# A GRU scan of 512 steps: TensorE's filling work laid out anew, output products in f16, weights loaded ahead of waits

## The edit

The four weight loads of a step that stand behind waits are issued ahead of them, as a load of its own, and the first product behind the wait uses the weights that are there. The filling is dealt out in single products: per block 96 f16 products of the experts' and shared up-projections, and the halves of the other products, go to other steps and gaps than before. The output product, before 4 f32 products over `halves`, becomes 12 f16 products over the high and low parts of `state`, which is now kept for two blocks of steps; ScalarE scales it and adds the bias, and VectorE adds the residual in one instruction and not in two. VectorE's and ScalarE's filling moves by a step here and there and is partly cut in two. In the set-up, maxima and low parts of the f16 weights are taken at other places, and the f32 scaling of `wq` on GpSimd is replaced by a scale from a sum over TensorE and a split into f16.

```diff
+X_RUN = 4 * KC * len(PARTS)
+Y_RUN = KC * KC * len(PARTS)
...
-        wqh = sb("wqh", [P, KC, D])
+        wqp = sb("wqp", [P, HPARTS, KC, D], F16)
...
-        state = sb("state", [P, KC, B, HPARTS], F16)
+        state = sb("state", [P, 2, STEPS, KC, B, HPARTS], F16)
+        ysb = sb("ysb", [P, KC, TOK])
...
+            def mm_loaded(o, w, x, start, stop):
+                return pe.add_instruction(mybir.InstMatmult(
+                    start_tensor_calc=start, stop_tensor_calc=stop, tile_size=(P, P), tile_position=(0, 0),
+                    bass_skip_group_check=True, ldweights=False, name=nc.get_next_instruction_name(),
+                    engine=mybir.EngineType.PE, ins=[pe.lower_ap(x), pe.lower_ap(w, for_matmul_weights=True)],
+                    outs=[pe.lower_ap(o)]))
...
+            def x_products(m2, par, lo, hi):
+
+                for n in range(lo, hi):
+                    run, at = divmod(n, X_RUN)
+                    c, at = divmod(at, KC * len(PARTS))
+                    k, part = divmod(at, len(PARTS))
+                    wpart, xpart = PARTS[part]
+                    p_, base, done = ((A1, SW1, a1_done), (A3, SW3, a3_done), (E47, RW1 + HS, ex47_done),
+                                      (A1, RW1, ex03_done))[run]
+                    if n == 0:
+                        if m2[1] == 2:
+                            pe.wait_ge(upw_done, 4)
+                        pe.wait_ge(xlo_done, fitted(m2))
+                    if n == 3 * X_RUN:
+                        pe.wait_ge(sa_done, count(m2, 1))
+                    i = mm(p_[:, c * TOK:(c + 1) * TOK], upw[:, wpart, k, base + c * P:base + (c + 1) * P],
+                           x16[:, par, xpart, k], at == 0, at == KC * len(PARTS) - 1)
+                    if n % X_RUN == X_RUN - 1:
+                        i.then_inc(done, 1)
...
-            def y_out(m, par):
-
-                pe.wait_ge(half_done, step_count(m, STEPS - 1) + 1)
-                if m[1] == 0:
-                    pe.wait_ge(split_w, 2)
+            def y_products(m, par, lo, hi):
+
+                if m[1] == 0 and lo == 0:
+                    pe.wait_ge(wq_low, 1)
+                for n in range(lo, hi):
+                    half, at = divmod(n, KC * len(PARTS))
+                    k, part = divmod(at, len(PARTS))
+                    wpart, spart = PARTS[part]
+                    i = mm(y_ps[:, half].rearrange("p (s b) -> p s b", b=B), wqp[:, wpart, k, half * P:(half + 1) * P],
+                           state[:, par, :, k, :, 1 - spart], at == 0, at == KC * len(PARTS) - 1)
+                if hi == Y_RUN:
+                    i.then_inc(y_done, 1)
+
+            def load_first(g, wpart):
+                pe.ldweights(whp[:, wpart, g, 0, 0:P])
+
+            def recur(p_, g, wpart, view, part, last=None, loaded=False):
+
                 for half in range(KC):
...
+                        put = mm_loaded if loaded and half == 0 and k == 0 else mm
+                        i = put(p_[:, half], whp[:, wpart, g, k, half * P:(half + 1) * P], view[:, k, part], False,
                                last is not None)
...
-                parts = state[:].rearrange("p k b a -> p k a b")
-
+                bp, bs = before(par, s)
+                old = state[:, bp, bs]
+                parts = old.rearrange("p k b a -> p k a b")
+
+                load_first(R, 0)
                 pe.wait_ge(st_hi, n)
-                recur(pr, R, 0, parts, 1)
+                recur(pr, R, 0, parts, 1, loaded=True)
                 recur(pr, R, 1, parts, 1)
+                load_first(R, 0)
                 pe.wait_ge(st_low, n)
-                recur(pr, R, 0, parts, 0, r_done)
-                update_gate(par, now).then_inc(z_done, 1)
+                recur(pr, R, 0, parts, 0, r_done, loaded=True)
+                update_gate(par, now, old).then_inc(z_done, 1)
 
             def step_end(m, par, s):
                 n = step_count(m, s)
                 ph = rh_ps[par][:, 1, :, s * B:(s + 1) * B]
+                load_first(H, 0)
                 pe.wait_ge(rh_hi, n)
-                recur(ph, H, 0, rhp, 0)
+                recur(ph, H, 0, rhp, 0, loaded=True)
                 recur(ph, H, 1, rhp, 0)
+                load_first(H, 0)
                 pe.wait_ge(rh_low, n)
-                recur(ph, H, 0, rhp, 1, h_done)
+                recur(ph, H, 0, rhp, 1, h_done, loaded=True)
...
                 m1, m2 = later(m, 1), later(m, 2)
+                q = 1 - par
+                if has_y and s == 0:
+                    y_products(later(m, -1), q, 0, 9)
                 if has_l0:
-                    if s == 0:
-                        if m[1] == 0:
-                            pe.wait_ge(upw_done, 4)
-                        pe.wait_ge(xlo_done, fitted(m2))
-                        up16(A1, SW1, par, (0,))
-                    if s == 1:
-                        up16(A1, SW1, par, (1,))
-                    if s == 7:
-                        up16(E47, RW1, par, (6,))
-                    if s == 8:
-                        up16(E47, RW1, par, (7,), ex47_done)
-                    if s == 9:
-                        pe.wait_ge(sa_done, count(m2, 1))
-                        up16(A1, RW1, par, (0,))
-                    if s == 10:
-                        up16(A1, RW1, par, (1,))
+                    for at, lo, hi in ((1, 11, 20), (7, 64, 73), (10, 77, 86)):
+                        if s == at:
+                            x_products(m2, par, lo, hi)
                     if s == 11:
-                        if m[1] >= 0:
-                            up16_half(A1, RW1, par, 3, 1, ex03_done)
                         if has_router:
                             pe.wait_ge(xpow_done, fitted(later(m, 3)))
                         pe.wait_ge(gs_done, count(m2, 1))
-                        l0_out(0, "s", (0,), start=True)
+                        l0_out(0, "s", (0, 1), start=True)
                     if s == 12:
-                        l0_out(1, "s", (0, 1))
+                        l0_out(1, "s", (1, 2))
                     if s == 13:
-                        l0_out(0, "r", (5, 6))
+                        l0_out(0, "r", (6, 7))
                     if s == 14:
                         l0_out(1, "r", (6, 7))
                         pe.wait_ge(ge03_done, count(m2, 1))
                     if s == 15:
                         l0_out(0, "r", (3,))
                         l0_out(1, "r", (0,))
-                if has_router and s == 4:
-                    scores(later(m, 3), 1 - par)
                 if has_l23:
                     if s == 2:
-                        low_in_rank(x2, u_done)
+                        mid_base(m1, (1,))
                     if s == 3:
                         mid_low(m1)
+                    if s == 4:
+                        up_base(m1, (0,))
                     if s == 5:
                         low_in_rank(g2, v_done)
                     if s == 6:
                         up_low(m1)
-                if m[1] == BLOCKS - 2 and s in (0, 1, 4, 7, 8, 9):
-                    keep_busy(1)
-                if m[1] == BLOCKS - 2 and s >= 10 or m[1] == BLOCKS - 1:
+                    if s == 8:
+                        project_part(q, 3, 5)
+                    if s == 9:
+                        project_part(q, 8, 10)
+                if m[1] == BLOCKS - 2 and s in (1, 7, 10) or m[1] == BLOCKS - 2 and s > 10 or m[1] == BLOCKS - 1 and s > 0:
                     keep_busy(2)
 
             def between_steps(m, par, s, has_y, has_l23, has_l0, has_router):
 
                 m1, m2 = later(m, 1), later(m, 2)
                 q = 1 - par
-                if has_l23:
-                    if s == 1:
-                        mid_base(m1)
-                    if s == 4:
-                        up_base(m1)
-                    if s == 7:
-                        pe.wait_ge(x3_done, count(m1, 1))
-                        pe.wait_ge(seeded, 2 * (m1[1] + 1))
-                        project(q, R, 0)
-                        project(q, R, 1)
-                    if s == 8:
-                        if has_router:
-                            sum_x(later(m, 3))
-                        project(q, Z, 0)
-                        project(q, Z, 1)
-                    if s == 9:
-                        project(q, H, 0)
-                        project(q, H, 1)
                 if has_y and s == 0:
-                    y_out(later(m, -1), q)
+                    y_products(later(m, -1), q, 9, Y_RUN)
                 if has_l0:
-                    if s == 2:
-                        up16(A1, SW1, par, (2, 3), a1_done)
-                    if s == 3:
-                        up16(A3, SW3, par, (0, 1))
-                    if s == 5:
-                        up16(A3, SW3, par, (2, 3), a3_done)
-                    if s == 6:
-                        up16(E47, RW1, par, (4, 5))
-                    if s == 10:
-                        up16(A1, RW1, par, (2,))
```

(149 more changed lines are left out.)

72 lines of the change are left out of this document (29 added, 43 removed).

## The computation

```python
x = x + _L0_cond_ref(x, ...)   # shared MLP (512 wide) + 8 experts of 128, top 2
x = x + _L1_cond_ref(x, ...)   # reduces to a gate per channel
x = x + _L2_cond_ref(x, ...)   # base and rank-8 products, gelu
x = x + _L3_cond_ref(x, ...)   # the GRU:
def step(H, xs):
    xz, xr, xh = xs            # xz = x @ Wxz.T + bxz, and so on
    Z = jax.nn.sigmoid(xz + H @ Whz.T + bhz)
    R = jax.nn.sigmoid(xr + H @ Whr.T + bhr)
    H_tilda = jnp.tanh(xh + R * H @ Whh.T + bhh)
    H_new = Z * H + (1.0 - Z) * H_tilda
    Y = H_new @ Whq.T + bhq
    return (H_new, Y)
```

## The kernel as it stood

| | |
|---|---|
| time before, median of 3 | 1216.37 us (1214.49 to 1218.01) |
| profiled execution | 1215.97 us, span 1214.3 us, granted clock 0.994 |
| TensorE products busy | 1201.2 us (99%), x23454 |
| TensorE weight loads busy | 1120.3 us (92%) |
| VectorE busy | 907.8 us (75%) |
| ScalarE busy | 485.6 us (40%) |
| chain that ended last | PE 95%, sync queue 2%, DMA 1%, VectorE 1% |

### One profiled run, no edit

The page is one execution under the profiler, slowest core; times in us unless marked ns, Lnnn a source line. Parts: engine busy times, 40 slices in busy tenths (PEclk is TensorE's granted clock), DMA queues, the critical chain, the costliest instruction groups (busy, mean ns, idle before and its releaser), DMA issues.

```text
span 1214.3 us, 56407 instructions
## 1 busy us (share of the span) xinstructions
PE 1201.2 (99%) x23454; PEld 1120.3 (92%) x23454; DVE 907.8 (75%) x5907; ACT 485.6 (40%) x2351; POOL 86.7 (7%) x165
## 2 busy tenths in 40 slices
PE   9899999999999999999999999999999999999998
PEld 8689999999999999999999999999999999999975
DVE  6458777777777777777777777777778777777765
ACT  1434444444444444344444444444434444444332
POOL 2100000000000000000000000000000000000000
PEclk9899999999999999999999999999999999999999
DMA  9410011101001111100011100111111011111000
GB/s 348 191 25 19 13 29 30 30 30 29 13 19 30 30 30 30 29 6 27 29 30 30 29 25 8 29 30 29 29 30 22 10 30 29 29 30 25 3 7 11
DMA packets 43297, 44.12 MB, mean 36 GB/s; under 512 B 7433, under 2 KB 39697, under 8 KB 41761
## 3 DMA queue, kind: packets, MB, share of 16 engines
q1 hardware_dynamic: 40720, 39.70, 11.5%
q10 hardware_dynamic: 2256, 0.76, 0.2%
q0 software_dynamic: 64, 0.07, 0.0%
HBM read 35.83 MB, written 4.69 MB: 33 GB/s over the span
## 4 chain that ended last, share of the span: by engine, by line
PE 95%; SPq 2%; DMA 1%; DVE 1%; issue 0%; ACT 0%; DVEq 0%; POOL 0%; POOLq 0%
PE bank L415 46%; PE gate_rh L415 37%; PE gate_z L415 12%; DMA wq<-in_wq 1%; SPq L322 1%; SPq L300 0%; SPq L320 0%; SPq L317 0%; DVE state L1228 0%; ACT rg L860 0%; DVE rhp L1212 0%; SPq L314 0%; ACT hin L860 0%; DVE hist L1230 0%; SPq L310 0%
## 5 line engine op out<-in xcount | busy, mean ns | idle before, releaser
L415 PE MATMUL gate_rh<-state,whp 128*128 128x8 f16 x6144 | 263.0, 167 | 1.8 <-DVE state L1232 0.7
L415 PEld LDWEIGHTS gate_rh<-state,whp 128*128 128x128 f16 x6144 | 233.9, 96 | 30.9 <-DVE state L1228 13.4
L415 PEld LDWEIGHTS gate_rh<-rhp,whp 128*128 128x128 f16 x6144 | 224.6, 96 | 36.6 <-DVE rhp L1212 8.0
L415 PE MATMUL gate_rh<-rhp,whp 128*128 128x8 f16 x6144 | 257.5, 167 | 0.6 <-DVE rhp L1212 0.3
L860 ACT ACTIVATE rg<-gate_rh 128x16 f32<-128x16 f32 x512 | 93.8, 183 | 397.7 <-PE gate_rh L415 397.7
L415 PE MATMUL bank<-x,upw 128*128 128x128 f16 x2880 | 218.6, 218 | 0.0
L415 PE MATMUL gate_z<-state,whp 128*128 128x16 f16 x4096 | 179.8, 176 | 0.0
L860 ACT ACTIVATE zg<-zsum 128x16 f32<-128x16 f32 x512 | 110.5, 216 | 169.6 <-DVE zsum L1217 169.6
L1212 DVE SCALAR_TENSOR_TENSOR rhp<-rg,hist 128x16 f16<-128x16 f32 x512 | 89.7, 175 | 117.6 <-ACT rg L860 101.7
L1228 DVE TENSOR_TENSOR_SCAN state<-zin,hin 128x32 f16<-128x32 f32 x512 | 115.1, 225 | 68.4 <-ACT hin L860 3.5
L415 PE MATMUL bank<-ge,rw 128*128 128x128 f32 x1024 | 165.3, 290 | 0.0
(11 more groups left out here) (189 smaller groups left out, 1602.9 us busy)
## 6 DMA issues: line engine op xcount, KB each, us to landing
gates<-gates_t SPq DMA_DIRECT2D x30, 512.0 KB, 5.4
aw<-in_aw SPq DMA_DIRECT2D x4, 2048.0 KB, 22.7
out<-osb SPq DMA_DIRECT2D x32, 128.0 KB, 3.1
xt<-in_xT SPq DMA_DIRECT2D x30, 128.0 KB, 5.5
rw<-in_rw SPq DMA_DIRECT2D x2, 1024.0 KB, 10.2
sw<-in_sw SPq DMA_DIRECT2D x3, 512.0 KB, 6.6
wh<-in_wh SPq DMA_DIRECT2D x3, 256.0 KB, 11.9
wx<-in_wx SPq DMA_DIRECT2D x3, 256.0 KB, 19.9
```

The lines of the kernel that those rows point to most:

```text
L415: return pe.matmul(o, w, x, start=start, stop=stop, skip_group_check=True)
```

## On the chip

Faster: a run takes 4.0% less time than it did.

| | before | after |
|---|---|---|
| time, median | 1217.0 us (1214.49 to 1218.01, 4 runs) | 1168.16 us (1166.79 to 1168.95, 4 runs) |
| profiled span | 1214.3 us | 1166.2 us |
| first tanh of the reset gate / last one | 67.73 / 1207.93 us | 61.45 / 1159.56 us |
| granted clock | 0.994 | 0.999 |

The ratio is 0.960, 95% interval 0.958 to 0.962: 4% faster. Of the 48.1 us between the spans, 6.3 lie ahead of the first step and 42.1 in the 512 steps.

The account below looks back on a forecast made before the run. The prediction took the recurrence of 512 sequential steps to bound the kernel, with filling overrunning gaps. From 1216 us it took 28 for the layout and 22 for the loads: 1166 us, range 1138 to 1192.

Parts of the forecast that it names:

- the new layout with the f16 output product: TensorE's filling dealt out evenly, output product from 1.02 to 0.68 us a block: 25 to 30 us less, 28 in the sum.
- the loads: Four weight loads a step issued ahead of waits: 20 to 50 us less over 512 steps, counted as only 22.
- set-up within 3 us: Set-up and tail, outside the recurrence's steps: time changes by no more than 3 us, counted as nothing in the sum.
- filled steps would fall to the length of the chain: Mid-kernel steps of 2.225 us fall to the 2.16 us of zeros steps, 0.065 us each: 25 to 30 us less.
- the chain and not the filling would then set the time: In the 512 steps, the chain TensorE, ScalarE, VectorE, read as 2.16 us, bounds filled steps once filling stops overrunning gaps.
- a load of its own could hold back the next: Rival at four waits a step: 25 ns each, 50 us, less the layout's 28: 1238 us; chance of slower 0.05.
- The later x2: In the filling of a block of steps, x2 coming later may cost 0.1 us a block.

## Afterwards

### Why the prediction was right

It said 1166 us, from 1216 less 28 for the new layout with the f16 output product, less 22 for the loads, set-up within 3 us. Measured: 1168.16 us, 0.960 of before. The main cause is the layout of TensorE's filling, 30 of the 48 us. Before, seven of sixteen steps took 2.24 to 2.34 us against about 2.16 in the rest, six of them because 8 f32 records stood in one gap; dealt out in halves, and with the output product in f16, all but two steps come down to 2.12 to 2.16 us. The total was hit in part by luck, since two misses cancelled: 28 + 22 + 0 us were forecast, and about 30 + 12 + 6 measured. Point by point:

- **That filled steps would fall to the length of the chain: right, and sized right.** Without the loads ahead of waits the new kernel takes 34.67 us a block against 35.63, and 0.96 x 31 filled blocks = 30 us; the prediction had 28, from 29 blocks at 1.04 us. Two undoings show the parts. With the f32 groups of the low-rank products and the input projections whole again the kernel took 1199.34 us, 31 us more; four of those five steps were back at 2.30 to 2.32 us, and the fifth at 2.55, for it also had to wait for its input (7 of the 31 us). With the output product back in f32 it took 1178.65 us, 0.34 us more in the one step that holds it. That is more than the layout gained there, 0.15 us, because the new layout has other products in the same gap; so the two undoings, 24 and 10 us, add up to more than the 30, and the f16 form is not worth 10 us of them.
- **That the chain and not the filling would then set the time: right.** With a third of the up-projections' products left out, 1.8 us of TensorE's work a block, the kernel took 1169.63 us, no less. TensorE's 99% busy said nothing of it.
- **Loads ahead of waits, 22 us: the mechanism was right, the term too large, and the waits were partly the wrong ones.** Without the loads it took 1180.71 us, so they give 12.5 us (11 in the kernel before, where they were added alone), 24 ns a step and not 40 to 100. The prediction read idle time of the load side ahead of the first products as waits that bind. But the wait for the low part of the same operand comes next and ends later: with loads ahead of the waits for high parts only the kernel took 1180.32 us, with loads ahead of those for low parts only 1166.87 us, all of the gain. The prediction had cut the gain to 22 us on the ground that full gaps would not let the steps fall further. That was not what held it back: the steps of the last block, with zeros products only, fell by no more, 2.16 to 2.13 us.
- **That a load of its own could hold back the next: did not happen.** The two loads ahead of the high waits, which bring nothing, also cost nothing that can be measured (1168.16 and 1166.87 us with and without them).
- **Set-up within 3 us: wrong, 6.3 us.** The prediction missed that GpSimd waited for the last weights to arrive before a small sum that TensorE needed. TensorE stood idle 4.42 us for it, and after that its granted clock was 0.50 for about 6 us, which made the next products 2.45 us longer. With that sum moved ahead of the wait, in the kernel before, the time was 1210.03 us, against 1215.1 in the same rounds.
- **The later x2 (the input of the low-rank layer), 0.1 us a block: the size about right.** Step 1 of the filling takes 2.20 us where its neighbours take about 2.14. But TensorE doesn't wait for x2 there. VectorE's product with the gate, which makes x2 and now stands in that step, starts the update gate's `zin` 0.08 us later; in before the same delay (0.33 us from the gate's tanh to `zin`, else 0.25) lay in step 0, which the output product had made longer anyway.

What stays open: whether the wait for `vm`, VectorE's input of a low-rank product, is all that makes step 6 of the filling 2.18 us long, in before as in after; and why a load that takes 96 ns gives no more than 24 ns a step when it is issued early.

### What to carry to other kernels

In a recurrence with work packed into its gaps, take a step with nothing but padding as the chain's length and list the steps that exceed it: only those are worth dealing out anew, and in units small enough for the gap. Where an operand comes in two parts, only the wait that ends last is worth a weight load ahead of it. Before you reorder small operations on an engine, look whether one of them stands in the hole between an operation and another that waits for its result: there it is free, and moved out of it, it costs its whole time in every step. And fill the gaps of the first steps too: idle time in them was followed here by stretches at half the clock.

### What the runs showed of the hardware

- A weight load shows 96 ns, but issued ahead of a wait it hid only about 24 ns a step over two binding waits: by the blocks 0.28 / 16 = 17 ns at the wait for the low part of `state` and 0.12 / 16 = 7 ns at that of `rhp`. The Trainium skill (TensorE: Matmul & The Clock Gate, Architectural detail) says that the engine's queue can pull a load ahead of running products. The load side of the kernel before, at the start of the step of the earlier trace rows, shows that this ends at a wait: the load side stands idle for 0.36 us until the scan is done.

```profile
1194.36 0.50 PEld L415 LDWEIGHTS gate_rh<-state,whp 128*128 128x128 f16 x12 [0.36 <-DVE state L1228]
```

- VectorE's small operations start 0.09 us apart without a wait between them and 0.20 us apart with a wait on the first one's result, and an independent operation fits in that hole free of charge; the order of two of them was worth 96 us on 1168.
- Twice in the kernel before TensorE's granted clock fell to 0.50 after idle time: after 4.42 us in the set-up for about 6 us, and after 0.58 us in the first filled block for 3 us, and for 6 us in the kernel whose sum was moved up. In after it was 1.00 in every stretch of 5 us up to 1160 us. The same 8 f32 records took 2.05 us there and 1.14 us at full clock.
- TensorE was busy for 99% of the span both with all 96 f16 up-projection products a block and with 64 of them, at the same time per block; its weight loads went from 95% to 92%. The first number does not tell that it had room, and the second only barely.
